# Last experts' results scattered with addition into a table of h, slot scores from the place products, embedding loads reordered

**Trace summary.** One profiled execution on the slowest core, in us unless ns is written; L12 is line 12 of the kernel. 1 busy time (PEld: TensorE's weight loads), 2 busy tenths in 40 slices (PEclk: granted clock), 3 DMA queues, 4 the chain that ended last, 5 costly groups with the idle time before them and its releaser, 6 DMA issues. The chain is left out here.

```text
span 1625.5 us, 31292 instructions
## 1 busy us (share of the span) xinstructions
PE 1333.5 (82%) x10198; PEld 1182.4 (73%) x10198; DVE 945.2 (58%) x1516; ACT 790.5 (49%) x1558; POOL 450.4 (28%) x507
## 2 busy tenths in 40 slices
PE   7789999999995469998347888988863699999990
PEld 5578888888874469998335656666562599999990
DVE  3535566666574735555664667767557355555555
ACT  0224444444441148776354444444331477777770
POOL 1310000000003212221344657666420122222214
PEclk9889999999995579999568999989986699999995
DMA  7300000000002153432300000000010512241227
GB/s 238 102 1 2 1 1 1 1 0 0 0 1 75 42 195 133 158 94 81 83 0 1 1 0 1 1 1 1 1 47 16 188 37 94 93 148 38 90 88 183
DMA packets 44627, 91.01 MB, mean 56 GB/s; under 512 B 10748, under 2 KB 31001, under 8 KB 39944
## 3 DMA queue, kind: packets, MB, share of 16 engines
q1 hardware_dynamic: 32656, 66.46, 12.8%
q0 software_dynamic: 6720, 18.36, 3.6%
q10 hardware_dynamic: 5176, 5.24, 1.0%
HBM read 189.51 MB, written 16.60 MB: 127 GB/s over the span
## 5 line engine op out<-in xcount | busy, mean ns | idle before, releaser
L1878 PE MATMUL ffn_ps<-ffn_xbT,ffn_w 128*128 128x128 f32 x2240 | 266.6, 278 | 1.1 <-DMA ffn_bias<-in_b 1.1
L1878 PEld LDWEIGHTS ffn_ps<-ffn_xbT,ffn_w 128*128 128x128 f32 x2240 | 260.7, 195 | 1.5 <-issue 1.5
L1914 ACT ACTIVATE ffn_hid<-ffn_ps,ffn_bias 128x128 f32<-128x128 f32 x560 | 159.8, 369 | 90.9 <-PE ffn_ps L1878 90.9
L1944 DVE TENSOR_TENSOR ffn_hid_low<-ffn_hid,ffn_hid_high 128x1024 fp32r<-128x1024 f32 x70 | 85.8, 1225 | 202.8 <-ACT ffn_hid_high L1920 202.8
L1949 DVE TENSOR_TENSOR ffn_w_low<-ffn_w,ffn_w_high 128x2048 fp32r<-128x2048 f32 x70 | 160.5, 2293 | 38.3 <-ACT ffn_w_high L1926 38.3
L1891 PE MATMUL ffn_ps<-ffn_w_high,ffn_hid_high 128*128 128x256 f32 x560 | 166.6, 297 | 12.7 <-issue 6.7
L1786 POOL DMA_INDIRECT ffn_y_rows<-ffn_yb,ffn_target x70 | 69.3, 990 | 340.2 <-DVE ffn_yb L1938 340.2
L1891 PE MATMUL ffn_ps<-ffn_w_low,ffn_hid_high 128*128 128x256 f32 x560 | 159.9, 286 | 0.0
L1891 PE MATMUL ffn_ps<-ffn_w_high,ffn_hid_low 128*128 128x256 f32 x560 | 159.9, 285 | 0.0
L1926 ACT ACTIVATE ffn_w_high<-ffn_w 128x2048 fp32r<-128x2048 f32 x70 | 133.1, 1901 | 0.2 <-DMA ffn_w<-in_W 0.2
L1891 PEld LDWEIGHTS ffn_ps<-ffn_w_high,ffn_hid_high 128*128 128x128 f32 x560 | 108.9, 194 | 18.7 <-issue 18.7
(11 more groups left out here) (259 smaller groups left out, 3383.6 us busy)
## 6 DMA issues: line engine op xcount, KB each, us to landing
ffn_w<-in_W SPq DMA_DIRECT2D x140, 1024.0 KB
ffn_bias<-in_b SPq DMA_DIRECT2D x70, 128.0 KB
patches<-in_patchesT SPq DMA_DIRECT2D x22, 333.0 KB
ffn_yg<-ffn_y_rows SPq DMA_DIRECT2D x21, 288.0 KB, 5.3
ffn_x_rows<-xr SPq DMA_DIRECT2D x22, 111.0 KB
ffn_x_rows<-ln_xn SPq DMA_DIRECT2D x22, 111.0 KB
out<-h SPq DMA_DIRECT2D x7, 288.0 KB
ffn_xb<-ffn_x_rows,ffn_source POOLq DMA_INDIRECT x70, 2.9
```

What stands on the lines that cost most here:

```text
L1878: mm = nc.tensor.matmul(ps1[:, (s * NU + u) % 4, q * BLOCK:(q + 1) * BLOCK], w1[:, s, kc, f * 128:(f + 1) * 128], xbT[:, s, kc, :], start= ...
L1914: ins = nc.scalar.activation(hid[:, f, :], ps1[:, (s * NU + u) % 4, q * BLOCK:(q + 1) * BLOCK], ACT.Silu, bias=bias1[:, s, f:f + 1])
L1944: nc.vector.tensor_tensor(hidl[:, k % 2, :, :], hid[:, :, :], hidh[:, k % 2, :, :].bitcast(F32), ALU.subtract).then_inc(hid_low, 1)
```

**Timings so far.**

| what | value |
|---|---|
| profiled execution | 1627.26 us |
| span of its trace | 1625.5 us |
| TensorE busy | 1333.5 us (82%) |
| VectorE busy | 945.2 us (58%) |
| ScalarE busy | 790.5 us (49%) |
| GpSimd busy | 450.4 us (28%) |
| granted TensorE clock, mean | 0.892 |

**Reference program.**

```python
h = tokens(x) + pos_embedding                      # patches (64, 36, 768) @ W.T + b, class token in front
h = h + attention(layernorm(h))                    # layer 0
h = h + top1_experts(layernorm(h))                 # layer 0: 8 experts, one per token, times its score
h = h + mamba2_glu_norm(layernorm(h))              # layer 1
h = h + L1_ffn(layernorm(h))                       # layer 1, the end of the kernel:

def L1_ffn(x):                                     # n = 2368 tokens, E = 8, two experts per token
    logits = silu(x @ rw1 + rb1) @ rw2 + rb2
    mask = top 2 of logits
    w = softmax(where(mask, logits, -inf))
    ye = silu(x @ we1[e] + be1[e]) @ we2[e] + be2[e]     # for every expert e
    return x + sum over e of w[:, e] * ye
```

**Change tried.** In the embedding SyncE issues the first patches, then the weights in three parts with a semaphore each, then the other constants and patches, and after the last patches the loads that ScalarE issued. In the last layer (`adding`) h is written to `y_rows` during `place`, GpSimd splits each score into three bf16 parts, and the place product returns each slot's score beside its token. Each block's result is scaled by it on VectorE and scattered with addition, one block after the other; at the end `y_rows` is copied to the output.

```diff
@@ embed, SyncE @@
+            rows = a["tok_WT"].rearrange("(c p) d -> p c d", p=128)
             def load(i, k):
                 reused(sp, embedded, i, NP)
                 sp.dma_start(patches[:, k, :, :], a["patchesT"][:, i, :, :]).then_inc(patches_in[k], 16)
+                if isinstance(i, int) and i == 0:
+                    for j in range(WPARTS):
+                        at = slice(j * span, (j + 1) * span)
+                        sp.dma_start(wT[:, at, :], rows[:, at, :]).then_inc(wT_in[j], 16)
+                    sp.dma_start(base[0:TT, :], a["cls_or_b"]).then_inc(loaded, 16)
+                    sp.dma_start(pos[0:TT, :], a["pos"]).then_inc(loaded, 16)
+                    sp.dma_start(ident[:, :], a["ident"]).then_inc(loaded, 16)
             run(sp, NT, NP, [(0, load)])
+            weights.issue(sp)
+            small.issue(sp)
@@ embed, ScalarE @@
-                if isinstance(i, int) and i == 2 * len(Split.NAMES):
-                    weights.issue(act)
-                    small.issue(act)
@@ place @@
+            PARTS = 5 if self.adding else 2
-                        mm = nc.tensor.matmul(psI[:, 0:2 * G], of_place[0:TT, j, i, :], of_group[0:TT, j, i, :],
+                    if self.adding:
+                        pe.wait_ge(scores_placed, 3 * j + 3)
+                        mm = nc.tensor.matmul(psI[:, 0:PARTS * G], of_place[0:TT, j, i, :], of_group[0:TT, j, i, :],
...
+                    for j in range(C):
+                        pool.wait_ge(grouped, j + 1)
+                        for q in range(3):
+                            nc.gpsimd.tensor_tensor(
+                                of_group[0:TT, j, :, 2 + q, :], at_group[0:TT, j],
+                                part[0:TT, j, q].unsqueeze(2).broadcast_to([TT, NT, G]), ALU.mult)\
+                                .then_inc(scores_placed, 1)
...
+                        for p, q in CUTS:
+                            sp.dma_start(rows[p:q], h[p:q, lo:hi, :]).then_inc(self.h_rows_in, 16)
@@ experts, GpSimd @@
+                    if b >= 4 and self.adding:
+                        d = b - 4
+                        pool.wait_ge(y_scaled, d + 1)
+                        if d == 0:
+                            pool.wait_ge(self.h_rows_in, 16 * 2 * -(-NT // 3))
+                        else:
+                            pool.wait_ge(stored[(d - 1) % 2], ((d - 1) // 2 + 1) * 16)
+                        pool.indirect_dma_start(
+                            self.y_rows, bass.IndirectOffsetOnAxis(ap=self.target[:, d:d + 1], axis=0),
+                            yb[:, d % 2, 0, :], None, compute_op=ALU.add).then_inc(stored[d % 2], 16)
@@ experts, SyncE @@
+                if self.adding:
+                    flat = out.rearrange("b t d -> (b t) d")
+                    sp.dma_start(flat, self.y_rows[0:IMAGES * TOK, :]).then_inc(h_stored, 16)
+                    sp.wait_ge(h_stored, 16)
+                    return
@@ experts, VectorE @@
+                    if self.adding:
+                        at = slice(b, b + 1) if isinstance(b, int) else bass.ds(b, 1)
+                        dve.wait_ge(kept2, b + 1)
+                        nc.vector.tensor_scalar(yb[:, s, 0, :], yb[:, s, 0, :], self.slot_score[:, at], None,
+                                                ALU.mult).then_inc(y_scaled, 1)
+                if self.adding:
+                    return
```

More of the change, by code:

```diff
@@ L374, in embed @@
         patches_in = [sem(f"patches_in{s}", c) for s in range(NP)]
+        WPARTS = 3
+        wT_in = [sem(f"wT_in{j}", c) for j in range(WPARTS)]
+        span = KP // WPARTS
         mhalf_set = sem("mhalf_set", c)
@@ L391, in load @@
                 sp.dma_start(patches[:, k, :, :], a["patchesT"][:, i, :, :]).then_inc(patches_in[k], 16)
+                if isinstance(i, int) and i == 0:
[5 more added lines that the diff above has]
+                    sp.dma_start(ident[:, :], a["ident"]).then_inc(loaded, 16)
             run(sp, NT, NP, [(0, load)])
+            weights.issue(sp)
+            small.issue(sp)
         @block.tensor
         def _(pe):
-            pe.wait_ge(loaded, 64)
             def project(i, k):
@@ L401, in project @@
                 for kc in range(KP):
+                    if isinstance(i, int) and i == 0 and kc % span == 0:
+                        pe.wait_ge(wT_in[kc // span], 16)
                     mm = nc.tensor.matmul(psE[0:TT, k % 2, 0:D], patches[:, k, kc, :], wT[:, kc, :],
@@ L404, in project, with turn @@
                 mm.then_inc(embedded, 1)
-            run(pe, NT, NP, [(0, project), (3, lambda i, k: ln.turn(pe, i, k))])
+            def turn(i, k):
+                if isinstance(i, int) and i == 0:
+                    pe.wait_ge(loaded, 48)
+                ln.turn(pe, i, k)
+            run(pe, NT, NP, [(0, project), (3, turn)])
         @block.vector
@@ L411, in _ @@
             nc.vector.memset(g["epsilon"][:, 1:2], 1e-6).then_inc(mhalf_set, 1)
-            dve.wait_ge(loaded, 64)
+            dve.wait_ge(loaded, 48)
             nc.vector.tensor_tensor(base[0:TT, :], base[0:TT, :], pos[0:TT, :], ALU.add).then_inc(base_done, 1)
@@ L1546, in __init__ @@
         self.x_rows = nc.dram_tensor(name + "_x_rows", (NTOK, D), F32, kind="Internal").ap()
-        self.y_rows = nc.dram_tensor(name + "_y_rows", (choices * NTOK + self.groups * 128, D), F32,
-                                     kind="Internal").ap()
+        self.adding = choices == 2
+        self.y_rows = nc.dram_tensor(name + "_y_rows", (NTOK + self.groups * 128, D), F32, kind="Internal").ap()
+        if self.adding:
+            self.h_rows_in = g["sem"](name + "_h_rows_in")
         self.g = g
@@ L1557, in allocate @@
         sb, n = self.g["sb"], self.name
+        if self.adding:
+            self.slot_score = sb(n + "_slot_score", [128, self.groups], c=c)
         self.hits = [sb(f"{n}_hit{j}", [128, NT, E], c=c) for j in range(self.choices)]
@@ L1591, in place @@
             group = sb(n + "group", [128, NT], c=c)
-            at_group = sb(n + "at_group", [128, NT, G], c=c)
-            of_group = sb(n + "of_group", [128, C, NT, 2, G], BF16, c=c)
+            at_group = sb(n + "at_group", [128, C, NT, G], c=c)
+            PARTS = 5 if self.adding else 2
+            of_group = sb(n + "of_group", [128, C, NT, PARTS, G], BF16, c=c)
+            part = sb(n + "score_part", [128, C, 3, NT], BF16, c=c)
+            left = sb(n + "score_left", [128, C, 2, NT], c=c)
+            grouped = sem(n + "grouped", c)
+            scores_placed = sem(n + "scores_placed", c)
+            parts_chain = sem(n + "parts_chain", c)
+            parts_added = sem(n + "parts_added", c)
             of_place = sb(n + "of_place", [128, C, NT, 128], BF16, c=c)
@@ L1623, in _ @@
                     pe.wait_ge(placed, j + 1)
+                    if self.adding:
+                        pe.wait_ge(scores_placed, 3 * j + 3)
                     for i in range(NT):
-                        mm = nc.tensor.matmul(psI[:, 0:2 * G], of_place[0:TT, j, i, :], of_group[0:TT, j, i, :],
+                        mm = nc.tensor.matmul(psI[:, 0:PARTS * G], of_place[0:TT, j, i, :], of_group[0:TT, j, i, :],
                                               start=i + j == 0, stop=i == NT - 1 and j == C - 1)
                 mm.then_inc(inverted, 1)
+            if self.adding:
+                @block.gpsimd
+                def _(pool):
+                    link = linker(pool, parts_chain)
+                    for j in range(C):
+                        score = self.scores[j][0:TT]
+                        link(nc.gpsimd.tensor_tensor(score, score, valid[0:TT], ALU.mult))
+                        link(nc.gpsimd.tensor_copy(part[0:TT, j, 0], score))
+                        link(nc.gpsimd.tensor_tensor(left[0:TT, j, 0], score, part[0:TT, j, 0], ALU.subtract))
+                        link(nc.gpsimd.tensor_copy(part[0:TT, j, 1], left[0:TT, j, 0]))
+                        link(nc.gpsimd.tensor_tensor(left[0:TT, j, 1], left[0:TT, j, 0], part[0:TT, j, 1],
+                                                     ALU.subtract))
+                        link(nc.gpsimd.tensor_copy(part[0:TT, j, 2], left[0:TT, j, 1]))
+                    for j in range(C):
+                        pool.wait_ge(grouped, j + 1)
[4 more added lines that the diff above has]
+                                .then_inc(scores_placed, 1)
+                @block.sync
+                def _(sp):
+                    h = self.g["h"]
+                    for lo in range(0, NT, 3):
+                        hi = min(lo + 3, NT)
+                        rows = self.y_rows[lo * TT:hi * TT, :].rearrange("(n p) d -> p n d", p=TT)
+                        for p, q in CUTS:
+                            sp.dma_start(rows[p:q], h[p:q, lo:hi, :]).then_inc(self.h_rows_in, 16)
             @block.vector
@@ L1673, in _ @@
                                                         in1=slot[0:TT], op0=ALU.mult, op1=ALU.add))
```

(51 more changed lines are left out.)

**Effect.** The edit saved 1.1% of the run time.

The kernel after took 1607.23 us (median of 5 runs, 1604.03 to 1610.6) against 1624.36 us for the kernel before; the ratio is 0.9894 with an interval of 0.9864 to 0.9924, so about 17 us were gained, 12 to 22 us within the interval.

A forecast was written before the change was run, and what follows sets the result against it. The prediction took TensorE to bound the experts and the vector chain to set placing. Embedding -13 us, placing +11 us and end -16 us sum to -18 us: 1606 us, between 1594 and 1619 us.

The forecast's parts named there:

- Embedding: Start of the kernel: fewer loads before the first tile and ScalarE's load issues moved to SyncE, together -13 us.
- the earlier start: In the embedding: about 590 KB needed in place of 1,390 KB, so the first tile ends some 4 us sooner.
- Placing: In `place`: GpSimd's products and mutual slowing 7 us, wider matmuls 3 us, score sums 1 us, together +11 us.
- Experts: Expert blocks: stay bound by TensorE; 0.97 us issue and 2.4 us landing of each adding scatter fit in 6.7 us.
- End: After the last scatter: one 2.4 MB copy replaces fetching, adding and storing; scaling and slower scatter cost 2 us; -16 us.
- The strongest way to slower: Experts: an adding scatter takes over 6.7 us, say 8, so 44 set the pace, about 1660 us; slower 0.08.

**Why the total came out near the forecast, and which steps were wrong.**

**The main cause.** The time fell by 17 us because of the embedding, whose own stage became 14.5 us shorter. The kernel before with the new embedding alone took 1605.7 us against 1627.6 us on the same chip, ratio 0.986; the kernel after with the old embedding took 1624.3 us, ratio 0.998 with an interval that holds 1. The scatter with addition saves 23 us at the end of the kernel and costs 12 us in placing and 7 to 11 us in the experts, so it about pays for itself.

**Embedding: -13 us were forecast, -14.5 us came.** The mechanism was right: less has to be loaded before the first product, and ScalarE no longer stands still to issue loads. Three parts were off and partly cancelled. The forecast gave 4 us for the earlier start; 2.9 us came. The first projection starts at 4.67 us in place of 11.54 us, but the second tile's patches now stand behind the constants, TensorE waits 2.58 us for them, and its first 48 matmuls take 13.75 us in place of 12.36 us. The forecast also took off 2 us because SyncE would close the stage; it does not. The loads that held ScalarE for 16.7 us were issued by SyncE in 13.5 us, and end 2 us before ScalarE's last copy. The gap of 9.4 us in TensorE and the slow clock behind it came back whole, 11.6 us, where 11 us were forecast.

**Placing: +11 us were forecast, +12.0 us came, but not in the way that was told.** The forecast had the products that GpSimd makes for the second choice end after VectorE's chain, and the two engines slow each other, 7 us for both. GpSimd ended 3 us before VectorE. The cost is the turns that the two engines take: VectorE's operations were 1.5 us longer for each of GpSimd's six products, 9 us in all (3.85 in place of 2.37 us, 4.58 in place of 3.09 us twice, 1.72 in place of 0.34 us, 5.50 in place of 2.37 us). The wider matmuls added 2.3 us where 3 us were forecast, and the sums that put the three score parts together 0.4 us where 1 us was. That the stage's total came out near the forecast is in part luck. With the same products made by VectorE itself, in 3.32 us for three, the stage took 42.9 us in place of 45.2 us.

The Trainium skill, "SBUF — State Buffer", section "SBUF: two separate sides", says that VectorE and GpSimd share one pair of ports under an exclusive lock that is held for a whole instruction, and that a VectorE operation with two SBUF inputs and a GpSimd operation that reads SBUF exclude each other. The trace agrees: the operations above have two SBUF inputs, and the 3.09 us and the 0.34 us operation were held up by the same 1.4 to 1.5 us, and not in proportion to their own length.

**Experts: no change was forecast, +11.4 us came. This is the step that failed.** The forecast asked only whether one scatter's issue and landing fit into a block of 6.7 us. By the median they do: the issue rose from 0.99 to 1.59 us, the landing's median from 2.4 to 3.8 us, and no wait of TensorE ended on the chain of scatters. What the forecast did not ask is what else used the DMA engines. At three changes of expert the weights came 2.2 us late, and TensorE then ran on at a lower granted clock (0.89 to 0.99 over stretches of 15 us, 1.00 in the kernel before): 6.6 us of waits and 5.0 us of lost clock. The waits come each time, the loss by the clock varies: in the kernel with the old embedding, and in the one whose score parts VectorE makes, TensorE waited 6.1 and 6.0 us, the clock fell behind one of the three waits only, and the experts took 326.8 and 325.8 us in place of 329.9 us.

With the addition left out of the scatters and every wait kept, the experts took 317.3 us, against 318.4 us before the change, and the kernel 1597.4 us. So it was the adding transfers, not the chain and not the scaling on VectorE. Whether they held up the weights themselves, or through the gathers, whose median issue over both layers rose from 0.97 to 1.40 us, stays open. The software queue that carries them shows 144 packets for each adding scatter where a plain one has 48 (10,944 against 6,720 packets in the whole kernel, 4,224 more for 44 scatters).

The Trainium skill, "DMA: Bandwidth & Descriptors", section "Issuing engines are not separate DMA queues", says that transfers started by any engine run on the same 16 DMA engines and interleave there. The runs agree with it: taking the addition out of transfers that GpSimd issues brought the waits for loads that SyncE issues from 6.6 us to 0.8 us.

**End: -16 us were forecast, -23.2 us came.** The mechanism was right, the price too high. The copy of 2.4 MB was priced at 12 us, from the traffic of the old end, and 6 us for start, landing and close; it took 9.6 us from issue to landing, and 1 us more to the end of the span. The scaling and the slower scatter cost about the 2 us that were allowed for them: from the last result to the copy's issue it was 5.0 us, where from the last result to the first fetch it had been 3.2 us.

**The sum.** -13 + 11 - 16 = -18 us stands against -14.5 + 12.0 + 11.4 - 23.2 = -14.3 us in the two traces, and 4.2 us more that lie in a stretch that was not changed, behind the attention: from the first `place` to the last it took 679.9 us before and 675.7 us after. In six traces, with either embedding and either end, it took 675.4 to 681.9 us, so the 4.2 us lie within the spread of the runs. That the total came out within 2 us is luck: the saving at the end was put 7 us too low, and the 11.4 us of the experts were left out.

**The strongest way to slower** was that an adding scatter takes over 6.7 us and sets the pace of the 44 blocks. It did not happen that way: 4 of the 44 scatters waited for the one before to land, up to 9.0 us and 25.4 us of GpSimd's time in all, and no wait of TensorE ended on one of them.

**What to carry to other kernels.**

Price a new kind of transfer by what it does to the transfers beside it, not only by whether it fits its own slot: look for the stage's tightest load, here the weights at a change of expert, for which TensorE waited 0.3 us already before the change. Work for a helper engine is not free where it takes turns with the engine that sets the stage: here six products on GpSimd cost VectorE 9 us, and making them itself 6.6 us. And a long series of small load issues belongs on an engine that nobody waits for: that move (11.6 us), with the loads reordered so that the first product needs least (2.9 us), made the whole gain here.

**What the runs showed of the hardware that was not expected.**

- An indirect scatter with addition counts three times the packets of a plain one and takes 1.59 us to issue in place of 0.99 us, for the same 128 rows of 1 KB.
- A copy of 2,368 KB from one table in memory to another, issued as one transfer, landed after 9.6 us: 253 GB/s of payload, each byte read and written.
- GpSimd and VectorE took turns by whole operations: VectorE's `of_place` began at 1248.51 us and took 4.58 us, 1.49 us over its 3.09 us, and the GpSimd product beside it ended 1.64 us after that start.
- The same 22 issues of small loads took ScalarE 17.0 us (38.05 to 55.09 us) and SyncE 13.5 us (61.13 to 74.58 us, later in the stage and so beside other transfers).
